# A single-core attention and FFN layer: five pairs instead of four ahead of the first scores, weights of queries and keys loaded in halves, and transposes that nobody reads on TensorE

## What was changed

Five pairs (0 to 4) and their scores for the maxima now stand ahead of the first scores; the PSUM areas of the first pairs and the pieces of the values of the first two sequences are dealt out anew, and the maxima of the second group are rounded for the shift at step 2 instead of step 3. Wq and Wk come as two transfers each, by halves of the heads; the largest elements are found per half and joined by one more operation, and the load of Wv is issued once the first half of Wq has landed. The low part of the first columns of Wq no longer waits for the high part of those of Wk. TensorE gets 24, 4, 6 and 16 transposes into S, which nobody reads, ahead of the first queries and keys. ScalarE splits the weights of the values later, after the first shift.

```diff
--- before.py
+++ after.py
@@ -25,6 +25,7 @@
 GH = 4
 HH = 8
 WP = 256
+WQ = 512
 
 Q_LEAD, MAX_LEAD, PV_LAG = 7, 6, 3
 FFN_LEAD, TAIL = 5, 9
@@ -41,6 +42,7 @@
 
 MAXIMA = {"pg": (6, 7, 8), "t1": (39, 40, 48)}
 MAX_COLS = {"qk": (0, 2), "v": (2, 3), "pg": (3, 5), "t1": (5, 6)}
+MORE = 6
 SUMS = 4
 P_SCALED = MAXIMA["pg"][2] + 1
 P_LOW = P_SCALED + 2
@@ -49,33 +51,33 @@
 TERN_OUT = (14, 16)
 GAINS1, LESS_LAST, BIAS1, BIAS1_ROW = 18, 24, 32, 35
 T1_SPLIT, GAINS2, MEAN2, T2_SPLIT, BIAS2 = MAXIMA["t1"][2] + 1, 53, 57, 59, 65
-VALUES_0 = (0, 2, 4, 6)
-FIRST = 4
+VALUES_0, VALUES_1 = (1, 2, 4, 6), (3, 5, 7, 8)
+FIRST = 5
 
 
 W_AT = {n: i + 1 for i, n in enumerate((
-    "part_q", "part_k", "top_qk", "diag_qk", "clip_qk", "inv_qk", "s_exp", "Wl0",
+    "part_q0", "part_k0", "part_q1", "part_k1", "part_qk", "top_qk", "diag_qk", "clip_qk", "inv_qk", "s_exp", "Wl0",
     "part_v", "top_v", "diag_v", "clip_v", "inv_v", "psums", "clip",
     "part_p", "part_g", "top_pg", "diag_pg", "clip_pg", "inv_pg", "s_y",
     "sc", "rsc", "gs2", "s_f2", "cmp0", "cmp1",
     "T1_last", "bias1", "part_t1", "top_t1", "diag_t1", "clip_t1", "inv_t1",
     "s_f1", "inv_f1", "s_f12", "T2_less", "bias2"))}
 HI_AT = {n: i + 1 for i, n in enumerate((
-    "Wh0", "W1_scaled", "Wh1", "W2_scaled", "Wh2", "Wv_scaled", "Wv", "W3_scaled", "Wh3", "Wp_scaled", "Wp",
+    "Wqh0", "Wkh0", "W1_scaled", "Wh1", "W2_scaled", "Wh2", "W3_scaled", "Wh3", "Wv_scaled", "Wv", "Wp_scaled", "Wp",
     "last", "T1", "lbrep1", "b1_row", "T1_scaled", "T1h", "T2", "T2h", "lbrep2"))}
-LO_AT = {n: i + 1 for i, n in enumerate(("Wl1", "Wl2", "Wvl", "Wl3", "Wpl", "tern0", "tern1", "T1_row", "T1l", "T2l"))}
+LO_AT = {n: i + 1 for i, n in enumerate(("Wl1", "Wl2", "Wl3", "Wvl", "Wpl", "tern0", "tern1", "T1_row", "T1l", "T2l"))}
 SETS = list(MAX_COLS)
 
 
 def qk_pairs(t):
 
-    first = {0: [4, 5], 1: [6, 7], 2: [8, 9]}
+    first = {0: [5, 6], 1: [7, 8], 2: [9]}
     return first.get(t, [t + Q_LEAD] if t + Q_LEAD < NP else [])
 
 
 def max_pairs(t):
 
-    first = {0: ([], [4]), 1: ([5], [6]), 2: ([7], [8])}
+    first = {0: ([], [5]), 1: ([6], [7])}
     return first.get(t, ([t + MAX_LEAD] if t + MAX_LEAD < NP else [], []))
 
 
@@ -102,7 +104,9 @@
 
 
 def value_piece(b, j):
-    if j % 2 and 1 <= b + 1 < B:
+    if HP * b + j in VALUES_1:
+        return 1, VALUES_1.index(HP * b + j)
+    if j % 2 and 2 <= b + 1 < B:
         return b + 1, j // 2
     return None
 
@@ -192,7 +196,8 @@
 
 def qk_bank_before(p):
 
-    return {0: None, 1: None, 2: None, 3: 0, 4: 3, 5: 1}.get(p, p - 2 if p <= Q_LEAD + FIRST - 1 else p - 1)
+    first = {0: None, 1: None, 2: None, 3: 0, 4: 1, 5: 3, 6: 4, 7: 5, 8: 6, 9: 7, 10: 9}
+    return first.get(p, p - 1)
 
 
 def layer(nc, x_in, wq_in, wk_in, wv_in, wp_in, bp_in, g1_in, lb1_in, w1_in, b1_in,
@@ -284,8 +289,9 @@
         ve2, r2, rs2 = ([sb(f"{n}_{i}", [P, FG]) for i in range(2)] for n in ("ve2", "r2", "rs2"))
 
 
-        q_in, k_in, v_in, p_in, w12_in, ffn_in, rows_in, bp_done = (
-            sem(f"s_load_{n}") for n in ("q", "k", "v", "wp", "w12", "ffn", "rows", "bp"))
+        q_in, k_in = ([sem(f"s_load_{n}{i}") for i in range(2)] for n in "qk")
+        v_in, p_in, w12_in, ffn_in, rows_in, bp_done = (
+            sem(f"s_load_{n}") for n in ("v", "wp", "w12", "ffn", "rows", "bp"))
         Q_IN, K_IN, V_IN, P_IN, W12_IN, FFN_IN, ROWS_IN, BP_IN = 16, 16, 16, 32, 32, 64, 32, 16
         edges = [0, 1, 2] + list(range(4, B + 1, 4))
         x_chunk = [sem(f"s_load_x{i}") for i in range(len(edges) - 1)]
@@ -346,7 +352,7 @@
         def qk_bank(p):
             if p == 2:
                 return misc_banks[misc_bank_no("qk", 2)]
-            return PV if p % 2 and p != 3 and p < Q_LEAD + FIRST - 1 else QK
+            return PV if p in (1, 4, 6, 8) else QK
 
         def max_bank(p):
             return S if p in (1, 3) else M
@@ -388,6 +394,11 @@
 
         def by_head(w):
             return w.rearrange("p (h e) -> p h e", h=H)
+
+        def load_half(e, i, w_in, half_):
+
+            heads = slice(half_ * H // 2, (half_ + 1) * H // 2)
+            return e.dma_start(by_head(Wqk[:, i, :])[:, heads, :], w_in[heads].rearrange("h d e -> d h e"))
 
         x_tok = x_in.rearrange("b (t p) d -> p (b t) d", p=P)
         out_tok = out.rearrange("b (t p) d -> p (b t) d", p=P)
@@ -407,7 +418,9 @@
                 e.dma_start(X[:, tl, :], x_tok[:, tl, :]).then_inc(x_chunk[c], 16)
 
             load_x(0)
-            e.dma_start(by_head(Wqk[:, 0, :]), wq_in.rearrange("h d e -> d h e")).then_inc(q_in, 16)
+            load_half(e, 0, wq_in, 0).then_inc(q_in[0], 16)
+            load_half(e, 0, wq_in, 1).then_inc(q_in[1], 16)
+            e.wait_ge(q_in[0], Q_IN)
             e.dma_start(by_head(Wv), wv_in.rearrange("h d e -> d h e")).then_inc(v_in, 16)
             load_x(1)
             e.dma_start(bp_all[:, :], bp_in.partition_broadcast(P)).then_inc(bp_done, 16)
@@ -524,7 +537,7 @@
                 h = QKh[p % QK_RING]
                 e.wait_ge(s_qkhi, p + 1)
                 if p >= 2:
-                    e.wait_ge(s_mx, p if p > FIRST else p - 1)
+                    e.wait_ge(s_mx, p if p >= FIRST else p - 1)
                 for t in range(NB):
                     for i in range(2):
                         rows = head_rows(i)
@@ -538,7 +551,7 @@
                 h, lo = QKh[p % QK_RING], QKl[p % QK_RING]
                 if p == 0:
                     e.wait_ge(s_sh16, 1)
-                    e.wait_ge(s_mx, FIRST)
+                    e.wait_ge(s_mx, GP)
                 elif jj == 0:
                     e.wait_ge(shift_in, 16 * g)
                 if p == 0:
@@ -573,7 +586,7 @@
                 if p:
                     e.wait_ge(s_o, p)
                 else:
-                    e.wait_ge(s_qklo, Q_LEAD + FIRST - 1)
+                    e.wait_ge(s_qklo, 9)
                 for t in range(NB):
                     tok = slice(t * P, (t + 1) * P)
                     for i in range(2):
@@ -731,20 +744,31 @@
                     e.wait_ge(s_ylo, g - 1)
                 e.transpose(yT_bank[g % 2][:, k * P:(k + 1) * P], y[g % 2][:, k, :], ident[:, :]).then_inc(s_yt, 1)
 
+            def kept_busy(n):
+
+                for _ in range(n):
+                    e.transpose(S[:, 0:P], ident[:, :], ident[:, :])
+
             e.wait_ge(s_ident, 2)
+            kept_busy(24)
             first_x_transposed()
-            maxima_turned("qk", "part_k")
+            kept_busy(4)
+            maxima_turned("qk", "part_qk")
+            kept_busy(6)
             maxima_spread("qk")
+            kept_busy(16)
             queries_keys(0)
+            max_scores(0)
+            queries_keys(1)
             maxima_turned("v", "part_v")
-            queries_keys(1)
-            max_scores(0)
             queries_keys(2)
+            max_scores(1)
             maxima_spread("v")
-            max_scores(1)
             queries_keys(3)
             max_scores(2)
+            queries_keys(4)
             max_scores(3)
+            max_scores(4)
             first_shift_turned()
             for t, u in attention_steps():
                 if t is not None:
@@ -777,8 +801,8 @@
             def first_w_high():
                 e.wait_ge(s_w, W_AT["inv_qk"])
                 for i in range(2):
-                    op = e.activation(Wh[:, i, w_cols(0)], Wqk[:, i, w_cols(0)], ACT.Identity, scale=inv[:, i:i + 1])
-                op.then_inc(s_hi, 1)
+                    e.activation(Wh[:, i, w_cols(0)], Wqk[:, i, w_cols(0)], ACT.Identity,
+                                 scale=inv[:, i:i + 1]).then_inc(s_hi, 1)
 
             def w_high(j):
                 for i in range(2):
@@ -871,14 +895,12 @@
 
             def step(t):
                 b, j = divmod(t, HP)
-                if t == FIRST - 1:
-                    shift_rounded(1)
                 group, last_group = shift_group(t), NP // GP - 1
                 if group == last_group:
                     shift_rounded(group)
                 if 0 <= t < NP:
                     exps(t)
-                if group is not None and t > FIRST and group != last_group:
+                if group is not None and group != last_group:
                     shift_rounded(group)
                 for p in qk_pairs(t):
                     qk_high(p)
@@ -921,22 +943,24 @@
                 e.activation(yTh[g % 2][:, :, :], yT_bank[g % 2].rearrange("p (k n) -> p k n", k=FG),
                              ACT.Copy).then_inc(s_yhi, 1)
 
-            e.dma_start(by_head(Wqk[:, 1, :]), wk_in.rearrange("h d e -> d h e")).then_inc(k_in, 16)
+            load_half(e, 1, wk_in, 0).then_inc(k_in[0], 16)
+            load_half(e, 1, wk_in, 1).then_inc(k_in[1], 16)
             first_x_high()
             first_w_high()
             w_high(1)
             qk_high(0)
             qk_high(1)
+            qk_high(2)
             w_high(2)
-            qk_high(2)
+            qk_high(3)
+            x_high(1)
+            qk_high(4)
```

(32 more changed lines are left out.)

## The program it belongs to

```python
x = L0_attn_query                                  # (32, 256, 128) float32
x = x + attn(_layernorm(x), Wq, Wk, Wv, Wp, bp)    # Wq, Wk, Wv: (16, 128, 64), Wp: (1024, 128)
x = x + ffn(_layernorm(x), ln1_g, ln1_b, w1, b1, ln2_g, ln2_b, w2, b2)

# attn
q = einsum('bnd,hde->bhne', x, Wq) / sqrt(64)
k = einsum('bmd,hde->bhme', x, Wk);  v = einsum('bmd,hde->bhme', x, Wv)
out = einsum('bhnm,bhme->bnhe', softmax(einsum('bhne,bhme->bhnm', q, k)), v)
out = swapaxes(out, -1, -2).reshape(32, 256, 1024) @ Wp + bp

# ffn
h = layer_norm(x, ln1_g, ln1_b) @ ternary_quant(w1).T + b1
out = layer_norm(gelu(h), ln2_g, ln2_b) @ ternary_quant(w2).T + b2
```

## The kernel as it stood

| | before |
|---|---|
| time, median of three | 1027.62 us |
| the profiled execution: time, span | 1027.85 us, 1026.1 us |
| TensorE (PE) busy | 992.7 us (97%) |
| VectorE (DVE) busy | 871.5 us (85%) |
| GpSimd (POOL) busy | 858.0 us (84%) |
| ScalarE (ACT) busy | 721.6 us (70%) |
| chain that ended last | PE 90%, DVE 5%, issue 2%, ACT 2% |

### Profiler output for the unedited kernel

The page is one execution under the profiler, slowest core; times in us unless marked ns, Lnnn a source line. Parts: engine busy times, 40 slices in busy tenths (PEclk is TensorE's granted clock), DMA queues, the critical chain, the costliest instruction groups (busy, mean ns, idle before and its releaser), DMA issues.

```text
span 1026.1 us, 39265 instructions
## 1 busy us (share of the span) xinstructions
PE 992.7 (97%) x16045; PEld 783.5 (76%) x16045; DVE 871.5 (85%) x1766; ACT 721.6 (70%) x1104; POOL 858.0 (84%) x834
## 2 busy tenths in 40 slices
PE   4899999999999999999999999999999999989998
PEld 2577778778777877777877777877777777778886
DVE  6898888888788888888888888888888888489998
ACT  4677667767666667666667766766666766679996
POOL 5689999998899999999999999999999997944442
PEclk9999999999999999999999999999999999999999
DMA  5112223222432133223233322223222332221111
GB/s 130 41 31 46 51 43 64 45 51 51 71 51 48 37 68 50 51 51 71 52 51 47 64 57 38 51 46 70 51 51 51 51 51 46 45 52 34 43 32 53
DMA packets 186737, 53.62 MB, mean 52 GB/s; under 512 B 168128, under 2 KB 186304, under 8 KB 186560
## 3 DMA queue, kind: packets, MB, share of 16 engines
q1 hardware_dynamic: 184496, 50.59, 26.4%
q10 hardware_dynamic: 2064, 0.52, 0.2%
HBM read 7.21 MB, written 4.19 MB: 11 GB/s over the span
## 4 chain that ended last, share of the span: by engine, by line
PE 90%; DVE 5%; issue 2%; ACT 2%; POOL 1%; DMA 1%; DVEq 0%; SPq 0%; POOLq 0%; ACTq 0%
PE S L561 15%; PE PV L583 8%; PE S L553 8%; PE PV L585 6%; PE PV L584 6%; PE QK L518 5%; PE M L531 5%; PE QK L520 5%; PE QK L519 5%; PE misc L618 3%; PE misc L619 3%; PE misc L617 3%; PE misc L599 2%; PE misc L598 2%; PE misc L597 2%
## 5 line engine op out<-in xcount | busy, mean ns | idle before, releaser
L996 POOL TENSOR_TENSOR pl<-p 128x1024 f16<-128x1024 f32 x256 | 484.5, 1893 | 65.8 <-ACT p L810 65.3
L810 ACT ACTIVATE p<-S,s_exp 128x1024 f32<-128x1024 f32 x256 | 285.2, 1114 | 123.7 <-PE S L561 123.6
L1163 DVE TENSOR_REDUCE negmax<-M 128x4 f32<-128x1024 f32 x252 | 307.3, 1219 | 50.4 <-PE M L531 48.2
L818 ACT ACTIVATE QKh<-QK 128x512 f16<-128x512 f32 x251 | 149.8, 597 | 134.6 <-PE QK L520 134.4
L583 PEld LDWEIGHTS PV<-V,p 128*128 128x128 bf16 x2048 | 185.2, 98 | 57.5 <-issue 36.6
L583 PE MATMUL PV<-V,p 128*128 128x65 f16 x2048 | 215.8, 194 | 3.7 <-DVE V L1189 2.5
L1183 DVE TENSOR_TENSOR QKl<-QK,QKh 128x512 f16<-128x512 f32 x251 | 172.7, 688 | 52.6 <-ACT QKh L818 52.1
L584 PE MATMUL PV<-V,p 128*128 128x64 f16 x2048 | 213.4, 192 | 0.0
L585 PE MATMUL PV<-V,pl 128*128 128x65 f16 x2048 | 212.6, 194 | 0.0
L584 PEld LDWEIGHTS PV<-V,p 128*128 128x128 bf16 x2048 | 189.2, 98 | 0.0
L585 PEld LDWEIGHTS PV<-V,pl 128*128 128x128 f16 x2048 | 188.8, 97 | 0.0
(11 more groups left out here) (182 smaller groups left out, 2254.8 us busy)
## 6 DMA issues: line engine op xcount, KB each, us to landing
result<-X SPq DMA_DIRECT2D x16, 256.0 KB, 2.3
X<-in_L_attn_query SPq DMA_DIRECT2D x7, 512.0 KB, 4.8
OT<-O SPq DMA_TRANSPOSE x64, 4.4
shift<-negmax SPq DMA_TRANSPOSE x63, 2.3
O<-in_L_attn_Wk ACTq DMA_DIRECT2D x1, 512.0 KB, 5.3
O<-in_L_attn_Wq SPq DMA_DIRECT2D x1, 512.0 KB, 5.6
O<-in_L_attn_Wv SPq DMA_DIRECT2D x1, 512.0 KB, 7.0
w<-in_L_ffn_w SPq DMA_DIRECT2D x2, 256.0 KB, 5.6
```

The source lines that it names most:

```text
L810: e.activation(p32[r][:, :, :, :].rearrange("p i m n -> p (i m n)"), S[:, :], ACT.Exp, scale=s_exp[:, :]).then_inc(s_ex, 1)
L996: e.tensor_tensor(pl[r][:, :, :, :].rearrange("p i m n -> p (i m n)"), p32[r][:, :, :, :].rearrange("p i m n -> p (i m n)"), p_high(r).rea ...
L1163: e.tensor_reduce(dst[:, :, NB * jj:NB * jj + NB], max_bank(p)[:, :].rearrange("p (i t m) -> p i t m", i=2, t=NB), AX.X, ALU.max, negate=T ...
```

## Forecast, written ahead of the run

The prediction took TensorE to bound the kernel from about 44 us on, VectorE and the wait for the first shift before. Gains of 1.3 + 3.35 - 0.45 = 4.2 us off 1027.6 gave 1023.4 us, range 1021.4 to 1026.2 us.

## Measured

About level: a run takes 0.22% less time than it did.

| | before | after |
|---|---|---|
| time, median of 19 runs each | 1028.61 us | 1026.03 us |
| ratio, 95% interval | | 0.9978 [0.9971, 0.9985] |
| profiled execution: time, span | 1027.85 us, 1026.1 us | 1026.16 us, 1024.3 us |
| TensorE busy | 992.7 us | 998.8 us |
| VectorE busy | 871.5 us | 874.0 us |

The kernel is faster by 2.58 us in the medians, by 1.5 to 3.0 us in the interval. TensorE is busy 6 us longer; the unread transposes alone keep it busy for 8.1 us (4.72, 0.60, 0.82 and 1.94 us).

A forecast was written before the change was run, and what follows sets the result against it.

The forecast's parts named there:

- The direction, faster: Whole kernel: forecast to become faster, chance 0.82, against 0.14 for the same and 0.04 for slower.
- bound by TensorE from about 44 us on: After the first 44 us: TensorE sets the pace, busy 793.78 of 800 us between 100 and 900 us.
- One piece of the values' work moved to a later step: Past step 4: one value piece moved there, with waits between halves of the split, costs about 0.45 us.
- The hole: Between 25 and 30 us: VectorE's 3.35 us of waiting for pair 4 should mostly close with that pair ready.
- the fifth pair is not in the way of the first scores: Ahead of the first scores: these want four maxima only, so the fifth pair does not delay them.
- The head: Chain behind the landing of Wq: loading by halves gains an estimated 1.3 us of at most 2.
- The slower way: Ahead of x's transposes: 24 unread ones at 0.48 us hold them some 5 us, about 1031 us; slower 0.04.
- the sum of 4.2 us: First 44 us: total gain forecast, 1.3 + 3.35 - 0.45 us, taking 1027.6 to 1023.4 us.
- The lower end of the range: Whole kernel: 1021.4 us, said to be reached with both terms, head and hole, in full.

## Afterwards

### Why the prediction was wrong

How far the change is ahead is told by the start of the exponential of a step, against the same step in the kernel before. At steps 4 to 8 (40 to 56 us) the change stood 4.4 us ahead, about what was forecast, and 2.6 us of it were given back by step 56 of 256. The main cause: half of that, 1.35 us between steps 9 and 12, went to two tiny VectorE products that waited for GpSimd. With these products (and a third) made by ScalarE the lead at step 12 was 4.05 us instead of 2.39 and the kernel took 1023.85 us (ratio 0.9960 [0.9947, 0.9973] instead of 0.9978 [0.9971, 0.9985]). The same edit to the kernel before won nothing (1.0004).

- **The direction, faster: right.** The ratio is 0.9978; 1026.03 us against 1028.61.
- **That the kernel is bound by TensorE from about 44 us on, and that the time won ahead of it is therefore won for good: this step failed.** It was read from a window that begins at 100 us. In the kernel before VectorE is busy 28.40 of the 30 us between 54 and 84 us, TensorE 27.92, and the chain that ended last has about 13.5 us on VectorE there and 6.5 on TensorE: scales and thresholds of the projection and feed-forward weights are prepared on VectorE. In the changed kernel s_y, one number per partition, took 0.93 us instead of 0.14, and gs2, four numbers, 1.47 instead of 0.40, each up to the end of a GpSimd operation. The Trainium skill, "SBUF — State Buffer", section "Who interferes with whom", says that VectorE and GpSimd share a pair of ports to SBUF, that a VectorE instruction with two SBUF inputs contends with a GpSimd instruction that reads SBUF, that one in a two-port mode contends with GpSimd too, and that the later one is blocked until the other ends. The trace agrees for these two: the products ended 0.01 and 0.03 us after GpSimd's operations, while a reciprocal with one input took 0.15 us in the middle of one. It does not agree for every GpSimd operation, as far as GpSimd's spans tell, and the measurement decides: in the kernel before s_y, with its two SBUF inputs, started and ended inside one of 128x2 numbers (0.72 us) and took 0.14 us. A full VectorE did not take the lead by itself: with the loads by halves alone it was 1.58 us at step 8 and at the last step.
- **One piece of the values' work moved to a later step, put at about 0.45 us together with smaller waits: the size was near, its second effect was missed.** The lead falls by 0.64 us at step 9, where the piece now stands. Its VectorE half (0.68 us) now stands ahead of s_y and puts it behind the start of GpSimd's longer operation (1.16 us). In both traced kernels with the moved piece and the products on VectorE they took 0.93 and 1.47 us; in all four with the values dealt as before they took 0.14 and 0.40 to 0.41 us. The piece was not moved by itself.
- **The hole, VectorE's idle time ahead of the next pair's maxima between 25 and 30 us, put at 3.35 us and credited to the fifth pair: this term was mis-sized.** The hole shrank only to 2.47 us: VectorE now waits for pair 5, whose queries and keys stand behind the first scores as those of pair 4 did before. With loads by halves and transposes but four pairs the hole stayed 3.35 us, the lead at step 8 was 3.14 us, and the time ratio 0.9979, nearly that of the whole change. So the fifth pair added 1.24 us at step 8, of which 0.64 is the postponed value piece, and nothing to the time. With the products on ScalarE some of it lasted: 4.05 us at step 12, against 3.36 with four pairs, whose products did not wait.
- **That the fifth pair is not in the way of the first scores, which want four maxima only: this failed too.** In TensorE's order its queries and keys stand ahead of the scores from which the fourth maxima are taken, and TensorE waited 0.99 us for GpSimd before them. With halves and transposes the first scores began at 22.59 us with five pairs and at 20.92 with four (24.07 in the kernel before). Without the transposes the five pairs even lost at step 8: the lead was 0.92 us, and 1.58 with four.
- **The head, the chain ahead of the first pairs, put at 1.3 us for the split loads: mis-sized the other way.** The halves alone gave 1.58 us at step 8 and kept it to the end (ratio 0.9982). Halves and transposes together gave 3.14 us. The transposes, which the prediction counted only as a risk, hold the matmuls of the first pairs 0.11 us apart, where they came 0.21 us apart without; the change without them won nothing (1.0001).
- **The slower way, unread transposes that hold up those of x: rightly held improbable.** The 24 took 4.72 us from 1.51 us on, 0.20 us each and not the 0.48 us of the lone transpose, and were done at 6.23 us; the transposes of x began at 7.49 us, when GpSimd had made their input.

It was luck that the sum of 4.2 us met the lead at step 8: its two terms were wrong in opposite directions. The time shows the part of it that lasted. The lower end of the range, 1021.4 us, does not follow from the two terms in full: at most 2 us and 3.35 us off 1027.6 us give 1022.3 us.

Another 0.58 us was lost from step 12 to 56, 0.35 of it at step 56, where TensorE waited 0.3 us for the transfer of the shift, which took 4.0 us to landing (median 2.3). In all four traced kernels with the unread transposes the shift's transfers issued between 200 and 220 us took 3.4 to 4.4 us, in the four without them 2.2 to 2.3 us. What slowed them was not tried.

### What to carry to other kernels

Before a gain ahead of a bound stage is counted as kept, look at the busy share of every engine in the stretch right behind the change, not in the middle of the run, and ask whether the change shifts one engine's work against another's there. Here a gain common to all engines passed a stretch in which VectorE was full (1.58 us at step 8 and at the end), while a piece of 0.68 us moved on VectorE alone came with two waits. Where VectorE and GpSimd are both 85% busy, look for small VectorE products on SBUF operands alone on the path, and try them on ScalarE. Before a deeper lead is credited with filling a hole, ask what the deeper lead itself puts ahead of the hole.

### What the runs showed of the hardware that was not expected

A VectorE product of 128x1 numbers, 0.14 us in the kernel before, took 0.93 us, and one of 128x4, 0.40 us there, 1.47 us, each up to the end of a GpSimd operation.

The clock that the transposes bring up doesn't last to the steady state. In the changed kernel the matmuls ran at the higher of the two levels (0.11 us apart, 2.4 GHz) until about 19.2 us, TensorE being busy 3.30 us between 15 and 20 us; then they came 0.21 us apart (1.2 GHz) until 25.9 us, with a mean granted clock of 0.50 between 20 and 25 us. With the same head of the program but three products on ScalarE that mean was 0.84, and the lead at step 0 1.52 us instead of 0.81: the moment at which the clock falls differed between these two executions, and by step 8 it mattered little (4.60 and 4.38 us). With the transposes alone it mattered more: the low clock lasted over pairs 4 and 5, and 1.59 us at the first scores became 0.74 us at step 8.

The first matmuls' pace is read from their spacing: in the kernel before they came 0.21 us apart from 13.56 us on, while the profile's clock column has 1.00 for 10 to 15 us.
